# A fifth tile per unit split by rows and turned by DMA in the second pass of an attention and expert block

## The chip, the cores and the metric

The kernel runs on one core of one Trainium2 chip. The metric is the device time of one execution in microseconds, the median of repeated runs.

## The reference, cut to what matters

One transformer block on x (1024 rows of 512): a layer norm, then the sum of x, an attention and a low-rank mixture of experts, all in float32. The change lies in the attention of 32 heads, of which this is the core:

```python
scores = (jnp.einsum('bhqd,bhkd->bhqk', q_nope, k_nope) + jnp.einsum('bhqd,bhkd->bhqk', q_pe, k_pe)) * QKD ** (-0.5)
...
topk_mask = jnp.zeros((b, s, s), bool).at[bi, qi, topk_idx].set(True)
mask = topk_mask & causal
scores = jnp.where(mask[:, None], scores, -jnp.inf)
attn = jax.nn.softmax(scores, axis=-1)
out = jnp.einsum('bhqk,bhkd->bqhd', attn, v).reshape(b, s, H * VD)
return out @ o_w
```

The mask keeps, for each query, the 128 best keys of an index score among those that are not later than it.

## The kernel before

Every float32 matrix is held as two float16 parts, a high one and the rest that it leaves (the low part), and each product is three matmuls (high by high, high by low, low by high). The 1024 queries are eight tiles of 128 rows. First come the projections, the index scores and the choice of the best keys, which leave an additive mask in `bias`. The attention is then worked off in 256 steps, numbered g. Steps 0 to 127 are the first pass (query tiles 0 to 3, all heads), steps 128 to 255 the second (tiles 4 to 7). A unit is eight steps: two heads by four tiles, in the order of `ORDERS`, which is 7, 4, 6, 5 in the second pass; even steps are the unit's first head and odd ones its second. With s = g % 8, the second pass thus has tile 7 at s 0 and 1, tile 4 at s 2 and 3, tile 6 at s 4 and 5 and tile 5 at s 6 and 7. Tile t needs 128 (t + 1) keys: 1024, 640, 896 and 768 columns.

For each step TensorE computes scores into one of two psS buffers (`scores`, L731, three steps ahead), VectorE adds the mask and takes the row minimum of the negated scores (`row_max`, L1297), which moves them to one of four SBUF buffers `pr_high`, and ScalarE takes the exponential in place (`exp_step`, L1024). For the sum with the values the probabilities must lie with keys on partitions, so each 128 by 128 block is transposed. There are two ways.

On TensorE: `nc.tensor.transpose` of the float32 blocks into a bank of psT (L788), in chunks of up to four blocks; ScalarE then writes the high part (`p_hi_chunk`, L835) and VectorE the low part (`p_low_chunk`, L1075), which frees the bank. In the second pass psT has two such banks, used in turn by the chunks and by other jobs: the rotary part of the queries for the unit after next (R, at s 1, L647 to L651), their latent part (L, at s 5, the same lines), and the transpose of the unit's output (O, at s 7, L767). Each use waits until the use before it in its bank is evacuated.

By DMA: GpSimd casts the rows to float16 (`rows_lo_`, L1567), subtracts to get the low part (L1569), and SP issues one transposing DMA for both parts (`turn`, L478). The row buffers are three in the second pass, the buffers for the turned columns four. VectorE's `row_max` reuses a `pr_high` buffer of four steps ago, and waits for `t_mm` if that step went by TensorE and for `row_lo` if it went by DMA. `TURNED` lists the s that go by DMA: 1 in the first pass, and 1, 3, 5, 7 in the second. For these, the exponential is scaled by a shift of the maximum (L1302, one column).

`values` (L758) is done two steps after its step for a tile turned by TensorE and six (first pass) or four (second pass) for one turned by DMA (`LAGS`); `due` lists which come in which step, after that step's bank uses.

All orders are written out by hand, each engine in its own program. GpSimd's order in a unit of the second pass is: `rope_low` (L1547) at s 0, which waits for a cast on ScalarE; rows of s 1; rows of s 3; `rope_cos` (L1535); rows of s 5; `rope_sin` (L1540, L1542), which waits for the swap, two DMAs that exchange even and odd rows (L425, L426); rows of s 7. In each `rows_lo_` is done one step early. SP's queue in a unit is: `place` of the next unit's queries (L435, four DMAs), `turn` of s 1, `turn` of s 3, the swap, `turn` of s 5, a load of the output product's weights (L487), `turn` of s 7. ScalarE does in step g the evacuations of that step, then the exponential of step g + 2, and at s 7 `rope_hi`, the cast that `rope_low` waits for.

The lines that matter:

```python
TURNED = ((1,), (1, 3, 5, 7))

def lag(g):
    return LAGS[half_of(g)] if turns(g) else 2
```

Of the kernel before, what the change touches and what calls it, by code (L numbers as in the profile page):

```python
# [23 lines left out]
P = 128  # L24
# [31 lines left out]
STEPS = 8 * NU  # L56
AHEAD = 3
LAGS = (6, 4)
TURNED = ((1,), (1, 3, 5, 7))


def block_kernel(nc, x, wcat, wik, wiq, qbT, wkT, wvT, qpe, ow, bm, qnorm, kvnorm, rbias,
                 cosq, sinq, cosk, sink, ident_d, causal_d, out):
    with ExitStack() as ctx:
# [3 lines left out]
        def sem(name):  # L68
            return ctx.enter_context(nc.semaphore(name))
# [169 lines left out]
        s_mm = sem("s_mm"); max_done = sem("max_done"); exp_done = sem("exp_done")  # L239
        t_mm = sem("t_mm"); p_hi = sem("p_hi"); p_lo = sem("p_lo")  # L240
        av_mm = sem("av_mm"); nmax_done = sem("nmax_done")
        row_hi = sem("row_hi"); row_lo = sem("row_lo")
        landed_low = [sem(f"landed_low{j}") for j in range(4)]; landed_high = [sem(f"landed_high{j}") for j in range(4)]
        ri_done = sem("ri_done"); o_done = sem("o_done")
        ot_mm = sem("ot_mm"); ot_hi = sem("ot_hi"); ot_lo = sem("ot_lo")
# [8 lines left out]
        def unit_of(g):  # L254
            return g // 8

        def half_of(g):
            return g // (8 * NP)
# [7 lines left out]
        def tile_of(g):  # L266
            return ORDERS[half_of(g)][g % 8 // 2]

        def turns(g):
            return g % 8 in TURNED[half_of(g)]  # L270

        def chunks(g):
            return 0 if turns(g) else half_of(g) + 1

# [3 lines left out]
        BY_DMA = [g_ for g_ in range(STEPS) if turns(g_)]  # L278
        BY_PE = [g_ for g_ in range(STEPS) if not turns(g_)]
        TURN_AT = {g_: d for d, g_ in enumerate(BY_DMA)}  # L280
        FLIP_AT = {g_: d for d, g_ in enumerate(BY_PE)}
        PE_LOW = sum(half_of(g_) == 0 for g_ in BY_PE)
        DMA_LOW = len(BY_DMA) - sum(half_of(g_) for g_ in BY_DMA)
# [5 lines left out]
        def pr_of(g):  # L289
            return pr_high[:, g % 4] if half_of(g) else pr_low[:, g % 8]  # L290
# [22 lines left out]
        def landing(d):  # L313

            return (landed_low[d % 4], 16 * (d // 4 + 1)) if d < DMA_LOW else \
                (landed_high[(d - DMA_LOW) % 4], 16 * ((d - DMA_LOW) // 4 + 1))
# [3 lines left out]
        def rows_of_turn(d):  # L320
            return rows_low[d % 4] if d < DMA_LOW else rows_high[(d - DMA_LOW) % 3]
# [511 lines left out]
        def _(act):  # L833
# [182 lines left out]
            def exp_step(g):  # L1016

                kw = P * (tile_of(g) + 1)
                if turns(g):
                    act.wait_ge(nmax_done, TURN_AT[g] + 1)  # L1020
                else:
                    act.wait_ge(max_done, g + 1)
                shift = nmax_s if turns(g) else nmax
                nc.scalar.activation(pr_of(g)[:, 0:kw], pr_of(g)[:, 0:kw], ACT.Exp, bias=shift[:, g % 8:g % 8 + 1],  # L1024
                                     scale=-1.0, accum_out=rsum[:, unit_of(g) % 2, col_of(g):col_of(g) + 1]).then_inc(exp_done, 1)

            def p_hi_chunk(bank, g, c):
                w = P * min(4, tile_of(g) + 1 - 4 * c)
                f = FLIP_AT[g]
                act.wait_ge(t_mm, TCUM[g] + c + 1)  # L1030
                if c == 0 and half_of(g) == 0 and f >= 4:
                    act.wait_ge(av_mm, summed(f - 4))
                elif c == 0 and half_of(g):
                    act.wait_ge(av_mm, summed(BY_PE[f - 3 if f == PE_LOW else f - 2]))
                copy(flipped(g)[:, 0, c * CH:c * CH + w], bank[:, 0:w], PR_S).then_inc(p_hi, 1)
# [8 lines left out]
            for g in range(STEPS):  # L1044
                for use in uses_of(g):
                    what, at, c = use
                    bank = psT[BANK[use]]
                    if what == "T":
                        p_hi_chunk(bank, g, c)
                    elif what == "O":  # L1050
                        ot_evac(bank, at)
                    elif what == "V":
                        vo_hi_(bank, at)
                    elif what == "L" or half_of(g) == 0:
                        q_evac(bank, what, at, half_of(g) == 1)
                if g + AHEAD - 1 < STEPS:
                    exp_step(g + AHEAD - 1)
                if g % 8 == 7 and unit_of(g) + 2 < NU:
                    rope_hi(unit_of(g) + 2)
            ot_evac(psT[0], NU - 1)  # L1060
# [344 lines left out]
        def _(pool):  # L1405
            g = nc.gpsimd
            g.memset(eps_t, EPS).then_inc(eps_ok, 1)
            g.memset(scaled, 1.0).then_inc(ones_ok, 1)
            pool.wait_ge(ones_ok, 1)
            g.memset(scaled[:, 4:8], PR_S).then_inc(eps_ok, 1)  # L1410
            g.memset(bias[:], 0.0).then_inc(idx_init, 1)
            g.memset(qlT[:, 3, :], 0.0).then_inc(ql_zero, 1)
            pool.wait_ge(idx_init, 1)
# [143 lines left out]
            def rows_lo_(x):  # L1557
                kw, d = P * (tile_of(x) + 1), TURN_AT[x]
                if 4 <= d < DMA_LOW:
                    pool.wait_ge(*landing(d - 4))  # L1560
                elif d - DMA_LOW == 0:
                    for s_, n_ in LAST_LANDED:
                        pool.wait_ge(s_, n_)
                elif d - DMA_LOW >= 3:
                    pool.wait_ge(*landing(d - 3))
                pool.wait_ge(exp_done, x + 1)
                g.tensor_copy(rows_of_turn(d)[:, 0:kw], pr_of(x)[:, 0:kw]).then_inc(row_hi, 1)  # L1567
                pool.wait_ge(row_hi, d + 1)
                g.tensor_tensor(rows_of_turn(d)[:, kw:2 * kw], pr_of(x)[:, 0:kw], rows_of_turn(d)[:, 0:kw],  # L1569
                                ALU.subtract).then_inc(row_lo, 1)  # L1570

# [85 lines left out]
```

## Time and profile before

| | us |
|---|---|
| median of 3 runs | 866.75 |
| range of the runs | 865.97 to 867.92 |
| the profiled execution's own time | 866.68 |
| its span, first to last instruction | 864.9 |
| mean granted TensorE clock | 0.994 of full speed |

| engine | busy us | share of the span |
|---|---|---|
| TensorE matmuls | 790.0 | 91% |
| TensorE weight loads | 489.1 | 57% |
| VectorE | 658.2 | 76% |
| ScalarE | 586.3 | 68% |
| GpSimd | 559.8 | 65% |

A row of the timeline gives the start, the duration, the engine, the line, the operation, what it writes and reads and its shape; in square brackets stands how long the engine was idle before it and what ended that. Matmuls overlap their successors, so the time that TensorE spends on a group is read from its start to the start of the next group, not from its duration. PE is TensorE, PEld its weight loads, DVE VectorE, ACT ScalarE, POOL GpSimd and SPq the queue of DMA issues on SyncE.

### The profile page before, as it was taken

What the parts mean: (1) busy time and instruction counts of PE and PEld (TensorE: products, weight loads), DVE (VectorE), ACT (ScalarE), POOL (GpSimd) and SP (SyncE); (2) the same over time, 40 slices, a digit from 0 to 9 for tenths busy, and PEclk for the clock granted to TensorE, in tenths of its full rate; (3) what the DMA queues carried; (4) which work ended last, traced back from release to release, by engine and by line L of the source; (5) the groups of instructions that cost most, each with busy time, mean ns of one, the idle gap of its engine ahead of it and who ended that gap; (6) DMA issues with size and microseconds to landing.
All of it is one profiled execution on the core that took longest, in us unless ns stands there. A gap on an engine that the chain in (4) does not pass through costs nothing.

```text
span 864.9 us, 20146 instructions
## 1 busy us (share of the span) xinstructions
PE 790.0 (91%) x7432; PEld 489.1 (57%) x7432; DVE 658.2 (76%) x1558; ACT 586.3 (68%) x1325; POOL 559.8 (65%) x478
## 2 busy tenths in 40 slices
PE   4999999978767989898987999999999999999998
PEld 2556545434434555555554677767767767764443
DVE  6367688899998999999998888888887888841000
ACT  3687799979886878888886767666776666740000
POOL 3177398968885676676676788878788888640000
PEclk9999999989999999999999999999999999999999
DMA  8022211213433655655654577777688888861110
GB/s 263 26 74 74 62 55 57 67 25 96 139 109 97 161 136 148 165 135 153 158 147 116 108 152 147 152 152 140 132 147 151 144 154 145 178 129 49 49 49 24
DMA packets 185697, 100.85 MB, mean 117 GB/s; under 512 B 133632, under 2 KB 159616, under 8 KB 185600
## 3 DMA queue, kind: packets, MB, share of 16 engines
q1 hardware_dynamic: 185600, 99.57, 49.9%
q8 instruction: 59, 0.97, 0.5%
q14 instruction: 38, 0.31, 0.1%
HBM read 36.62 MB, written 6.29 MB: 50 GB/s over the span
## 4 chain that ended last, share of the span: by engine, by line
POOL 32%; PE 24%; issue 13%; DVE 12%; DMA 8%; SPq 8%; ACT 3%; POOLq 0%; DVEq 0%; ACTq 0%
PE psS L804 10%; DMA arena<-arena 7%; SPq L478 5%; POOL bias L1516 5%; POOL arena L1542 4%; POOL arena L1540 4%; PE psT L602 4%; POOL arena L1547 3%; PE psS L615 3%; DVE m L1232 3%; POOL ikT L1569 3%; POOL arena L1569 3%; DVE bias L1239 2%; POOL bias L1569 2%; SPq L425 2%
## 5 line engine op out<-in xcount | busy, mean ns | idle before, releaser
L731 PE MATMUL psS<-keyT,arena 128*128 128x512 f16 (+3 forms) x1152 | 230.1, 328 | 7.4 <-DVE small L1297 4.0
L835 ACT ACTIVATE arena<-psT 128x512 f16<-128x512 f32 (+3 forms) x344 | 162.0, 502 | 102.2 <-PE psT L788 64.2
L1297 DVE CUSTOM_DVE_ANT_0 arena<-psS,bias 128x512 f32<-128x512 f32 (+7 forms) x256 | 191.4, 751 | 36.0 <-PE psS L731 16.1
L1024 ACT ACTIVATE arena<-arena,small 128x512 f32<-128x512 f32 (+7 forms) x256 | 197.5, 774 | 29.6 <-DVE small L1297 24.0
L1075 DVE SCALAR_TENSOR_TENSOR arena<-psT,arena 128x512 f16<-128x512 f32 (+3 forms) x262 | 135.2, 536 | 24.4 <-ACT arena L835 23.9
L731 PEld LDWEIGHTS psS<-keyT,arena 128*128 128x128 f16 x1152 | 91.8, 98 | 71.8 <-issue 13.3
L615 PE MATMUL psS<-ikT,big 128*128 128x512 f16 (+3 forms) x528 | 103.8, 341 | 23.0 <-DVE bias L1165 20.9
L788 PE MATMUL psT<-ident,arena 128*128 128x128 f32 x672 | 105.2, 277 | 17.0 <-DVE arena L1075 9.5
L1516 POOL TENSOR_TENSOR bias<-arena,bias 128x768 f32<-128x768 f32 (+2 forms) x48 | 91.4, 1909 | 25.4 <-ACT arena L905 14.7
L788 PEld LDWEIGHTS psT<-ident,arena 128*128 128x128 f32 x672 | 77.3, 141 | 45.0 <-ACT arena L1024 29.1
L615 PEld LDWEIGHTS psS<-ikT,big 128*128 128x128 f16 x528 | 49.3, 100 | 72.3 <-DVE bias L1165 28.4
L1239 DVE MATCH_REPLACE8 bias<-m,bias 128x768 f32<-128x768 f32 (+4 forms) x112 | 89.9, 809 | 0.0
L1232 DVE MAX8 m<-bias 128x8 f32<-128x768 f32 (+4 forms) x112 | 87.5, 816 | 0.5
L1540 POOL TENSOR_TENSOR arena<-arena,sq 128x512 f32<-128x512 f32 x32 | 40.8, 1276 | 65.5 <-DMA arena<-arena 65.5
L758 PEld LDWEIGHTS psO<-val,arena 128*128 128x128 f16 x1728 | 66.1, 98 | 10.7 <-DVE arena L1075 1.6
L758 PE MATMUL psO<-val,arena 128*128 128x64 f16 x1728 | 69.5, 193 | 0.8 <-DVE arena L1075 0.8
L835 ACT ACTIVATE big<-psT 128x512 f16<-128x512 f32 (+1 forms) x64 | 36.2, 566 | 45.4 <-PE psT L767 32.0
L835 ACT ACTIVATE arena<-arena 128x512 f16<-128x512 f32 (+1 forms) x112 | 62.7, 591 | 0.2 <-DMA arena<-in_wiq 0.2
L1422 POOL TENSOR_TENSOR arena<-arena 128x512 f16<-128x512 f32 x32 | 37.5, 1174 | 38.4 <-ACT arena L835 38.4
L1075 DVE SCALAR_TENSOR_TENSOR big<-psT,big 128x512 f16<-128x512 f32 (+1 forms) x64 | 41.8, 653 | 26.8 <-ACT big L835 26.8
L1547 POOL TENSOR_TENSOR arena<-arena 128x512 f16<-128x512 f32 x32 | 37.1, 1160 | 37.4 <-ACT arena L835 37.2
L1165 DVE SCALAR_TENSOR_TENSOR bias<-psS,arena,bias 128x512 f32<-128x512 f32 (+3 forms) x64 | 45.1, 746 | 14.1 <-ACT psS L928 13.6
(165 smaller groups left out, 1404.1 us busy)
## 6 DMA issues: line engine op xcount, KB each, us to landing
arena<-arena SPq DMA_DIRECT2D x192, 128.0 KB, 2.4
arena<-in_wiq SPq DMA_DIRECT2D x32, 256.0 KB, 2.8
arena<-in_ow SPq DMA_DIRECT2D x16, 512.0 KB, 3.8
arena<-in_qbT SPq DMA_DIRECT2D x16, 256.0 KB, 2.5
wvo_parts<-arena SPq DMA_DIRECT2D x16, 256.0 KB, 2.2
arena<-in_qpe SPq DMA_DIRECT2D x16, 128.0 KB, 3.0
arena<-in_x SPq DMA_DIRECT2D x8, 256.0 KB, 2.9
out<-arena SPq DMA_DIRECT2D x8, 256.0 KB, 2.0
```

The source lines that it names most:

```text
L615: last = mm(bank[:, c:c + w], iq[:, a, n, t * P:(t + 1) * P], ikT[:, b, c:c + w], start=(a, b) == (0, 0), stop=(a, b) == (1, 0))
L731: last = mm(bank[:, k:k + w], Q[:, u % 2, h, a, q:q + P], keyT[:, b, h, k:k + w], start=(a, b) == (0, 0), stop=(a, b) == (1, 0))
L758: last = mm(dst, src[:, a, j * P:(j + 1) * P], val[:, b, j, :], start=j == 0 and n == 0, stop=j == nb - 1 and n == 2)
L788: last = nc.tensor.transpose(bank[:, (j % 4) * P:(j % 4 + 1) * P], pr_of(g)[:, j * P:(j + 1) * P], ident[:])
L804: mm(psS[u][:, 0:CH], big[:, a, n, ds(t * P, P)], wvo[n][:, b, :], start=n == 0 and (a, b) == (0, 0), stop=False)
L835: return nc.scalar.activation(dst, src, ACT.Copy, scale=scale)
L1024: nc.scalar.activation(pr_of(g)[:, 0:kw], pr_of(g)[:, 0:kw], ACT.Exp, bias=shift[:, g % 8:g % 8 + 1], scale=-1.0, accum_out=rsum[:, unit_o ...
L1075: return v.scalar_tensor_tensor(out=dst, in0=src, scalar=scale, in1=hi, op0=ALU.mult, op1=ALU.subtract)
L1232: v.max(m8[:, slot], bias[:, TOFF[t]:TOFF[t + 1]]).then_inc(tk_max, 1)
L1239: v.match_replace(out=row, in_to_replace=m8[:, slot], in_values=row, imm_value=TAKEN).then_inc(tk_rep, 1)
L1297: v.tensor_tensor_reduce(out=pr_of(g)[:, 0:kw], in0=bank[:, 0:kw], in1=bias[:, TOFF[t]:TOFF[t + 1]], scale=-c_s, scalar=3e38, op0=ALU.add, ...
L1516: g.tensor_tensor(row, src[:, 0:P * (t + 1)], row, ALU.add).then_inc(sum_done, 1)
```

## The change

In the second pass s 2, the first head's tile 4, joins the steps that are turned by DMA. Its five blocks are no longer transposed on TensorE, its two chunks no longer evacuated by ScalarE and VectorE, its values are summed four steps later instead of two. The cast to float16 of this one step is put on ScalarE (`rows_hi_`, in the step before it, behind the exponential of s 3), and GpSimd does only the difference, waiting for `row_cast`. Where the other rows wait for a count of `row_hi`, that count now leaves out the casts of ScalarE. The scale of the output columns follows `TURNED` (five small fills at the start in place of one).

```diff
-TURNED = ((1,), (1, 3, 5, 7))
+TURNED = ((1,), (1, 2, 3, 5, 7))
+CAST_BY_ACT = (2,)
...
+        def cast_by_act(g):
+            return half_of(g) == 1 and g % 8 in CAST_BY_ACT
...
+        HIGH_AT, cast_ = {}, [0, 0]
+        for g_ in BY_DMA:
+            cast_[cast_by_act(g_)] += 1
+            HIGH_AT[g_] = cast_[cast_by_act(g_)]
...
+            def rows_hi_(x):
+                kw, d = P * (tile_of(x) + 1), TURN_AT[x]
+                act.wait_ge(*landing(d - 3))
+                act.wait_ge(exp_done, x + 1)
+                copy(rows_of_turn(d)[:, 0:kw], pr_of(x)[:, 0:kw], 1.0).then_inc(row_cast, 1)
...
                 if g + AHEAD - 1 < STEPS:
                     exp_step(g + AHEAD - 1)
+                if g + 1 < STEPS and cast_by_act(g + 1):
+                    rows_hi_(g + 1)
...
-            g.memset(scaled[:, 4:8], PR_S).then_inc(eps_ok, 1)
+            for s_ in TURNED[1]:
+                ins = g.memset(scaled[:, col_of(s_):col_of(s_) + 1], PR_S)
+            ins.then_inc(eps_ok, 1)
...
-                pool.wait_ge(exp_done, x + 1)
-                g.tensor_copy(rows_of_turn(d)[:, 0:kw], pr_of(x)[:, 0:kw]).then_inc(row_hi, 1)
-                pool.wait_ge(row_hi, d + 1)
+                if cast_by_act(x):
+                    pool.wait_ge(row_cast, HIGH_AT[x])
+                else:
+                    pool.wait_ge(exp_done, x + 1)
+                    g.tensor_copy(rows_of_turn(d)[:, 0:kw], pr_of(x)[:, 0:kw]).then_inc(row_hi, 1)
+                    pool.wait_ge(row_hi, HIGH_AT[x])
                 g.tensor_tensor(rows_of_turn(d)[:, kw:2 * kw], pr_of(x)[:, 0:kw], rows_of_turn(d)[:, 0:kw],
                                 ALU.subtract).then_inc(row_lo, 1)
```

## Rows read from the trace of the kernel before

**Rows 1.** Windows, 650 to 700 us: busy time by engine, granted clock, DMA share.

```profile
core 0: us, PE busy (x) PEld busy (x) DVE busy (x) ACT busy (x) POOL busy (x), PEclk, DMA share, GB/s
650.00:700.00 50.00, 49.58 (x655) 35.48 (x654) 41.68 (x92) 34.29 (x71) 40.50 (x33) 1.00 0.85 148
```

**Rows 2.** Timeline, GpSimd: one unit, and three other starts of L1547.

```profile
514.46 1.16 POOL L1547 TENSOR_TENSOR arena<-arena 128x512 f16<-128x512 f32 x1 [2.49 <-ACT arena L835]
...
664.78 1.16 POOL L1547 TENSOR_TENSOR arena<-arena 128x512 f16<-128x512 f32 x1 [1.13 <-ACT arena L835]
...
667.00 2.13 POOL L1569 TENSOR_TENSOR arena<-arena 128x1024 f16<-128x1024 f32 x1
...
669.88 1.41 POOL L1569 TENSOR_TENSOR ikT<-arena,ikT 128x640 f16<-128x640 f32 x1
...
672.46 0.94 POOL L1567 CAST bias<-arena 128x896 f16<-128x896 f32 x1
...
677.18 1.27 POOL L1540 TENSOR_TENSOR arena<-arena,sq 128x512 f32<-128x512 f32 x1 [1.81 <-DMA arena<-arena]
...
683.57 1.16 POOL L1547 TENSOR_TENSOR arena<-arena 128x512 f16<-128x512 f32 x1 [1.13 <-ACT arena L835]
...
702.36 1.16 POOL L1547 TENSOR_TENSOR arena<-arena 128x512 f16<-128x512 f32 x1 [0.59 <-ACT arena L835]
...
739.93 1.16 POOL L1547 TENSOR_TENSOR arena<-arena 128x512 f16<-128x512 f32 x1 [2.43 <-ACT arena L835]
```

**Rows 3.** Waits, 500 to 760 us: us in total, times, longest us.

```profile
PEld psT L767 <- DVE arena L1075: 6.8, 14, 0.7
...
POOL arena L1547 <- ACT arena L835: 19.7, 13, 2.5
POOL arena L1540 <- DMA arena<-arena: 18.7, 13, 2.4
```

**Rows 4.** Timeline, TensorE matmuls: s 2 and s 4 of the same unit.

```profile
668.88 0.71 PE L788 MATMUL psT<-ident,arena 128*128 128x128 f32 x5
669.42 0.86 PE L758 MATMUL psT<-val,arena 128*128 128x64 f16 x24
...
673.36 0.60 PE L758 MATMUL psT<-val,arena 128*128 128x64 f16 x15
673.80 1.46 PE L731 MATMUL psS<-keyT,arena 128*128 128x512 f16 x6
675.09 0.38 PE L647 MATMUL psT<-qlT,w1hi 128*128 128x512 f16 x1
```

**Rows 5.** Timeline, VectorE, same unit: chunks of s 2, maximum of s 7, chunks of s 4.

```profile
670.39 0.88 DVE L1075 SCALAR_TENSOR_TENSOR arena<-psT,arena 128x512 f16<-128x512 f32 x2
...
672.91 0.96 DVE L1297 CUSTOM_DVE_ANT_0 arena<-psS,bias 128x768 f32<-128x768 f32 x1 [0.53 <-PE psS L731]
...
673.98 1.15 DVE L1075 SCALAR_TENSOR_TENSOR arena<-psT,arena 128x512 f16<-128x512 f32 x2
```

**Rows 6.** Timeline, ScalarE, same unit: `rope_hi` of the unit before, chunks of s 2.

```profile
664.08 0.62 ACT L835 ACTIVATE arena<-arena 128x512 f16<-128x512 f32 x1
...
669.51 0.77 ACT L835 ACTIVATE arena<-psT 128x512 f16<-128x512 f32 x2 [2.23 <-PE psT L788]
```

**Rows 7.** Timeline, SP's queue: three issues of the same unit, and a long one elsewhere.

```profile
614.94 2.50 SPq L478 DMA_TRANSPOSE arena<-ikT  x1
...
669.16 1.33 SPq L478 DMA_TRANSPOSE arena<-arena  x1
671.31 1.38 SPq L478 DMA_TRANSPOSE arena<-ikT  x1
672.79 1.03 SPq L425 DMA_DIRECT2D arena<-arena  x1
```

**Rows 8.** Line L478, whole span: issue times of one kind in ns, time to landing.

```profile
L478 SPq DMA_TRANSPOSE arena<-arena x29: 1246/1440/2885, 296.8 to 762.6; - x29
...
DMA to landing us min/median/max: 3.1/4.0/6.1
```

More of the change, by code:

```diff
@@ L241, in block_kernel @@
         av_mm = sem("av_mm"); nmax_done = sem("nmax_done")
-        row_hi = sem("row_hi"); row_lo = sem("row_lo")
+        row_hi = sem("row_hi"); row_cast = sem("row_cast"); row_lo = sem("row_lo")
         landed_low = [sem(f"landed_low{j}") for j in range(4)]; landed_high = [sem(f"landed_high{j}") for j in range(4)]
```

## The prediction

> **What bounds the kernel now.** First the windows view: in a stretch inside the second pass TensorE is busy 49.58 of 50 us, at a granted clock of 1.00 throughout, against 40.50 for GpSimd and 41.68 for VectorE [rows 1]. Everything the change touches lies in this pass, which repeats one unit of eight steps sixteen times; one unit takes 683.57 - 664.78 = 18.79 us, read from two successive starts of the same GpSimd instruction [rows 2]. I name the steps s0 to s7 and the heads' tiles likewise: s0, s2, s4, s6 are the first head's tiles 7, 4, 6, 5, and s1, s3, s5, s7 the second head's, which already go by DMA.
>
> Then the table of waits. TensorE shows one regular wait, at the output transpose of step 7 (L767) for VectorE: 6.8 us over 14 units [rows 3]. So a unit is TensorE's own work with a few tenths of air. But GpSimd is not as free as its 81% looks. It waits in two places per unit, 1.5 us for ScalarE before L1547 and 1.4 us for the swap DMA before L1540 [rows 3]. Its remaining work and the swap form a ring that needs nothing from TensorE: the rows of s1 (L1569), the transposes by DMA, the swap queued behind them on SP, L1540, L1542, the rows of s7, L1547, and the next unit's s1. The only air in that ring is the wait for ScalarE at L1547. It differs from unit to unit; the thirteen values in order of time are 2.49, 1.97, 2.51, 1.93, 1.04, 1.20, 1.66, 0.67, 1.13, 1.13, 0.59, 0.98, 2.43, together 19.73 us (the first, the smallest and the last are in [rows 2], the total in [rows 3]).
>
> **TensorE: what goes.** Five transposes of s2 leave each unit. From their start to the next group's start is 669.42 - 668.88 = 0.54 us [rows 4]. Their two bank uses leave the ring of psT, which has no price of its own. The values of s2 (0.44 us, 673.80 - 673.36) move from step 4 to step 6, between the transposes of s6 and the output transpose, so that the latter no longer waits: 6.8/14 is 0.49 us of weight-load idle [rows 3], of which I count 0.3, since matmuls in flight cover a part. What they leave behind in step 4 is late next: the latent job of step 5 needs its bank, and so VectorE's low part of s4.
>
> **That next wait, worked out.** VectorE's row maximum of s7 reuses the buffer of s3 and so waits until GpSimd has split s3. In the unit shown GpSimd starts L1547 at 664.78 because ScalarE was done then, and splits s3 at 669.88 + 1.41 = 671.29 [rows 2]. The new difference of s2 stands ahead of it, 1.41 us by the equal instruction of s3, so 672.70. TensorE would let the row maximum start at 672.91 - 0.54 = 672.37; it starts at about 672.75 instead. From there to the low part is 673.98 - 672.91 = 1.07 us, and its first chunk takes about 0.7 of the 1.15 us pair [rows 5], so the bank is free at 674.55. TensorE arrives at 675.09 - 0.54 - 0.44 = 674.11 [rows 4] and waits 0.45. The unit as TensorE sees it, when GpSimd is no later than ScalarE lets it be, is 18.79 - 0.54 - 0.3 + 0.45 = 18.4 us. This is a floor, not the forecast.
>
> **ScalarE and VectorE.** ScalarE loses the two high chunks of s2 (the pair 0.77 us [rows 6]) and gains one cast of 640 columns from SBUF. The nearest row is the 512-column cast of L835, 0.62 us, so about 0.78 [rows 6]: no net cost. It is queued behind the exponential of s3 and ahead of that of s4. ScalarE idles 2.23 us right after, and GpSimd wants the cast only after the difference of s1, 669.13, so nobody waits for it; were that cover gone, 0.78 us would fall on the exponential of s4. Its wait for a landing three turns back concerns s5 of the unit before. VectorE loses the two low chunks, 0.88 us [rows 5], and gains a shift of the maximum, one instruction on one column, which can't cost more than the chunks it stands for; I count nothing. Neither engine is on the path except where said. The start-up's four additional fills of one column run on GpSimd in the first microseconds, hidden by the loads of the input; uncovered they would cost, once, far under 4 x 0.94 us, the shortest GpSimd row shown here, which is 896 columns wide [rows 2].
>
> **GpSimd and SP: what is added.** GpSimd's own sum grows by 1.41 us. SP gets one more transpose of a 640-column tile, between those of s1 and s3, and behind both stands the swap that L1540 waits for. In the unit shown SP issues s1 at 669.16, s3 at 671.31 and the swap at 672.79, and L1540 starts at 677.18, 8.05 us after s1 was ready [rows 2, 7]. How much later does the swap land? From below: s3 itself is ready 1.4 us later, since GpSimd did s2 first. From above: SP works on the three transposes back to back, and a 640-column one has held it for 1.38 us here and 2.50 us at 614.94 [rows 7], which with the gap between issues makes 2.55. I take 1.7, nearer to the shorter: after s1 (1.3 to 2.9 us on SP, start to landing 3.1 to 6.1 [rows 8]) the queue is usually still busy when s2 is ready, so its occupancy counts, but the 2.5 us values are the rarer ones. This shift is the term I know least. The reuse of the row buffers adds a wait of its own: the cast of s5 on GpSimd now waits for the landing of s1, at worst 6.1 us after issue [rows 8], and GpSimd arrives 672.46 + 1.41 - 669.16 = 4.7 us after it. That is 0 to 1.4 us, and it is hidden by the wait for the swap, which lands later still; without this cover it would come on top. Behind SP's new wait stand only s3, the swap and s5; place and product loads come after those, and the values of s5 are summed a whole lag of four steps later.
>
> **The sum.** The ring of GpSimd then needs 18.79 - w + 1.7, where w is the old wait at L1547, and a unit takes this or 18.4, whichever is longer. The seven units with w from 0.59 to 1.20 (sum 6.74): 7 x 20.49 - 6.74 = 136.69 against 131.53, so +5.2 us. The other six give 18.4, 18.52, 18.4, 18.56, 18.83 and 18.4, together 111.1 against 112.7, so -1.6. The first unit is about even, and the last two, which have no swap, gain 0.54 each: -1.1. In all +2.4 on the profiled 866.68, which is 0.07 below the median of the runs: **869.1 us**, 0.3% slower.
>
> **Rivals.** (a) *The transfer is hidden*: SP and the DMA engines take s2 while GpSimd splits s3, and only GpSimd's 1.4 us shifts the swap. For it: s1 and s3 were issued 2.15 us apart with 1.33 on SP, a hole of 0.8 [rows 7]. Against: in other units there is no hole. Then the seven late units give 7 x 20.19 - 6.74 = 134.6 (+3.1), the others 110.5 (-2.2), with the edges -0.2: 866.5 us, no change. The Trainium skill, "DMA: Bandwidth & Descriptors", section "Latency and other measured facts", gives 261 GB/s for a DMA transpose; the 327,680 bytes of s2 would by it be an estimated 1.26 us, under GpSimd's time, and the sum would be this rival's. The rows of SP, 1.38 to 2.50 us, do not agree with so short a time. (b) *TensorE stays the bound*: at L1540 the wait for the swap absorbs s2. The two waits of GpSimd add up to 2.95 us per unit (18.7 + 19.7 over 13, [rows 3]), so the wait for the swap runs from 0.4 to 2.4 us under one and the same order of SP's queue. If what stretches it in the seven late units is not the transposes ahead but something that passes at its own time, a swap issued later lands when it did before: GpSimd, ready 1.81 us early in the unit shown, is then still 0.4 us early. Thirteen units fall to 18.4, 13 x -0.39 - 1.1 = -6.2: 860.5 us, faster. It decides as long as the shift in the late units stays under about 0.6 us. For it: that spread of 2 us, and TensorE busy 49.58 of 50 against 40.50 [rows 1]; against: the order of SP's queue, in which the swap comes after three transposes. (c) *The queue backs up*: the transposes hold SP for 2.55 us more in each unit, late units 7 x 21.34 - 6.74 = 142.6 (+11.1), the others 115.05 (+2.3), edges -1.1: 879 us. It decides from a shift of about 2 us on.
>
> **How the numbers follow.** Forecast 0.40, (a) 0.25, (b) 0.27, (c) 0.08. The range 860 to 877 leaves out most of (c) and the lower part of (b). Faster by over 0.2% (1.7 us, about what a measurement can tell from no change) is (b) and a little of (a), 0.29; within it 0.25; slower, the forecast and (c), 0.46. Because both signs are likely: the forecast's own range is 866.5 to 874.
>
> **What would show it.** In the profile after, L1547's wait for ScalarE should be gone in about half the units and L1540's wait for the swap about as long as before or longer; VectorE should wait for GpSimd before the row maximum of s7, and TensorE before L647 of step 5. The unit should be near 19.0 us on average. If L1547 still waits for ScalarE in every unit, (b) is right; a unit above 19.5 us speaks for (c). I am wrong if the swap's landing does not move with the number of transposes ahead of it.

## The result, and the profile after

The changed kernel takes 879.41 us (median of 4 runs, 877.92 to 881.47), the kernel before 867.34 us beside it (4 runs, 865.97 to 869.63): a ratio of 1.0139, interval 1.0119 to 1.0158. It is 12 us slower, where 2.4 us were forecast. The profiled execution's span is 879.4 us against 864.9, so the trace has 14.5 us to account for: the one profiled is the slowest of its four.

Lines of the code have moved: L1547 (`rope_low`) is now L1565, L1540 and L1542 (`rope_sin`) L1558 and L1560, L1567 and L1569 (cast and difference of a row tile) L1588 and L1590, L478 (`turn`) L486, L425 and L426 (the swap) L433 and L434, L435 (`place`) L443, L1297 (`row_max`) L1313, L1320 (the scale of the sums' reciprocals) L1336, L1075 (`p_low_chunk`) L1091, L788 L796, L835 L843 and L647 to L651 (R and L) L655 to L659.

The windows view of the stretch of [rows 1], same columns:

```profile
650.00:700.00 50.00, 43.47 (x546) 29.20 (x545) 36.07 (x77) 31.13 (x62) 41.08 (x33) 0.97 0.70 139
```

TensorE was busy 49.58 of these 50 us and now is 43.47; GpSimd hardly changes, 40.50 to 41.08. These 50 us hold the longest units; from 500 to 750 us the same view has TensorE busy 248.19 us before and 232.67 now. The pass is no longer bound by TensorE's own work. Between the first and the last start of `rope_low`, units that all took 18.78 to 18.80 us now take from 18.69 to 21.13. In order of time the thirteen that [rows 2] answers to are 18.78, 19.74, 18.73, 18.69, 20.04, 19.90, 19.65, 21.06, 21.11, 21.13, 19.65, 19.11, 18.70: mean 19.71, together 12.0 us more than before. The rest of the 14.5 is at the edges: the one unit ahead of these takes 0.37 more and begins 0.55 earlier, and the stretch from the last `rope_low` to the end, 125.0 us before (864.9 - 739.93), is 127.6.

One of the long units on GpSimd, in the timeline, answering to [rows 2]; `rope_low` stands at both ends, L1590 on 128x1024 is s 1, the first 128x640 s 2, the second s 3:

```profile
652.09 1.15 POOL L1565 TENSOR_TENSOR arena<-arena 128x512 f16<-128x512 f32 x1
...
654.30 2.13 POOL L1590 TENSOR_TENSOR bias<-arena,bias 128x1024 f16<-128x1024 f32 x1
656.40 1.40 POOL L1590 TENSOR_TENSOR arena<-arena 128x640 f16<-128x640 f32 x1
...
658.54 1.40 POOL L1590 TENSOR_TENSOR ikT<-arena,ikT 128x640 f16<-128x640 f32 x1
...
662.01 0.93 POOL L1588 CAST bias<-arena 128x896 f16<-128x896 f32 x1 [0.84 <-DMA arena<-bias]
...
668.01 1.28 POOL L1558 TENSOR_TENSOR arena<-arena,sq 128x512 f32<-128x512 f32 x1 [3.09 <-DMA arena<-arena]
...
671.61 1.64 POOL L1590 TENSOR_TENSOR arena<-arena 128x768 f16<-128x768 f32 x1
673.20 1.15 POOL L1565 TENSOR_TENSOR arena<-arena 128x512 f16<-128x512 f32 x1
```

`rope_low` no longer waits for ScalarE at either end; GpSimd waits 3.09 us for the swap instead, and 0.84 us for the landing of the turn of s 1 before it may cast s 5. From the end of the s 1 difference, 656.43, to `rope_sin` are 11.58 us; in the unit of [rows 2] it was 8.05. SP's queue in this unit, answering to [rows 7]:

```profile
653.68 3.71 SPq L443 DMA_DIRECT2D arena<-arena  x4
657.48 2.12 SPq L486 DMA_TRANSPOSE arena<-bias  x1
659.69 1.69 SPq L486 DMA_TRANSPOSE arena<-arena  x1
661.48 1.49 SPq L486 DMA_TRANSPOSE arena<-ikT  x1
663.06 0.69 SPq L433 DMA_DIRECT2D arena<-arena  x1
```

The three transposes follow each other without the hole of [rows 7], and `place` runs until 657.39, so that s 1, ready at 656.43, is taken a microsecond late. What this does to TensorE, in two rows of the timeline: VectorE's row maximum of s 3 of the next unit waits for the buffer that GpSimd's difference of s 7 (671.61, above) reads, and R at step 1 waits behind VectorE:

```profile
673.28 0.82 DVE L1313 CUSTOM_DVE_ANT_0 arena<-psS,bias 128x640 f32<-128x640 f32 x1 [3.63 <-POOL arena L1590]
```

```profile
674.95 0.39 PE L655 MATMUL psT<-qlT,w1hi 128*128 128x512 f16 x1 [2.88 <-DVE arena L1091]
```

After that idle stretch the granted clock is at its lower level, 1.2 of 2.4 GHz, for 3.41 us, by the windows view. In 500 to 755 us of the kernel before it was 1.00 throughout.

```profile
676.06:679.47 3.41, 3.41 (x30) 2.08 (x29) 1.04 (x3) 1.13 (x2) 3.41 (x3) 0.50 0.83 174
```

The waits of the second pass, 500 to 775 us, columns as in [rows 3] (us in total, times, longest):

```profile
POOL arena L1558 <- DMA arena<-arena: 21.9, 13, 3.1
...
PE psT L655 <- DVE arena L1091: 11.9, 12, 2.9
...
PE psT L796 <- DVE arena L1091: 5.3, 5, 1.2
...
POOL arena L1588 <- DMA arena<-arena: 4.4, 3, 2.9
...
POOL arena L1565 <- ACT arena L843: 3.5, 3, 1.8
```

The wait for ScalarE went from 19.7 us in 13 units to 3.5 in 3. TensorE, which had one regular wait of half a microsecond a unit [rows 3], now has 17 us of waits for VectorE.

### The profile page after: what moved, and what is told of

Read it like the earlier page. It is cut to its first block, busy times and chain, and to the rows that moved or that the text cites. A ratio compares the mean times of both kernels' runs of the same rounds, so it can differ in the third digit from the quotient of the medians.

```text
span 879.4 us, 20006 instructions
## 1 busy us (share of the span) xinstructions
PE 786.9 (89%) x7352; PEld 478.0 (54%) x7352; DVE 656.7 (75%) x1542; ACT 588.6 (67%) x1309; POOL 580.6 (66%) x498
## 4 chain that ended last, share of the span: by engine, by line
PE 26%; POOL 23%; DVE 22%; issue 13%; DMA 6%; ACT 5%; SPq 5%; POOLq 0%; DVEq 0%; ACTq 0%
PE psS L812 9%; DVE m L1248 5%; POOL bias L1534 5%; DMA arena<-arena 5%; DVE arena L1313 4%; SPq L486 4%; DVE bias L1255 4%; PE psT L610 4%; POOL bias L1590 3%; DVE arena L1091 3%; POOL arena L1590 3%; PE psS L623 3%; ACT arena L843 3%; POOL ikT L1590 2%; DVE bias L1181 2%
## 5 line engine op out<-in xcount | busy, mean ns | idle before, releaser
L1313 DVE CUSTOM_DVE_ANT_0 arena<-psS,bias 128x512 f32<-128x512 f32 (+7 forms) x256 | 191.8, 752 | 60.2 <-PE psS L739 27.0
L843 ACT ACTIVATE arena<-psT 128x512 f16<-128x512 f32 (+4 forms) x312 | 150.1, 509 | 74.0 <-PE psT L796 39.1
L1091 DVE SCALAR_TENSOR_TENSOR arena<-psT,arena 128x512 f16<-128x512 f32 (+3 forms) x230 | 121.0, 544 | 20.0 <-ACT arena L843 19.6
L796 PE MATMUL psT<-ident,arena 128*128 128x128 f32 x592 | 95.6, 279 | 22.9 <-DVE arena L1091 15.7
L796 PEld LDWEIGHTS psT<-ident,arena 128*128 128x128 f32 x592 | 67.3, 141 | 50.8 <-ACT arena L1032 30.2
L1558 POOL TENSOR_TENSOR arena<-arena,sq 128x512 f32<-128x512 f32 x32 | 40.8, 1276 | 69.0 <-DMA arena<-arena 69.0
L843 ACT ACTIVATE big<-psT 128x512 f16<-128x512 f32 (+1 forms) x64 | 36.1, 565 | 50.0 <-PE psT L775 36.6
L843 ACT ACTIVATE arena<-arena 128x512 f16<-128x512 f32 (+2 forms) x118 | 67.1, 598 | 1.6 <-POOL arena L1560 1.2
L1440 POOL TENSOR_TENSOR arena<-arena 128x512 f16<-128x512 f32 x32 | 37.5, 1174 | 38.1 <-ACT arena L843 38.1
L1091 DVE SCALAR_TENSOR_TENSOR big<-psT,big 128x512 f16<-128x512 f32 (+1 forms) x64 | 41.8, 653 | 22.3 <-ACT big L843 22.2
L1590 POOL TENSOR_TENSOR arena<-arena 128x640 f16<-128x640 f32 (+4 forms) x35 | 54.7, 1564 | 2.4
L1181 DVE SCALAR_TENSOR_TENSOR bias<-psS,arena,bias 128x512 f32<-128x512 f32 (+3 forms) x64 | 45.1, 746 | 13.9 <-ACT psS L936 13.4
```

The lines of the kernel that those rows point to most:

```text
L796: last = nc.tensor.transpose(bank[:, (j % 4) * P:(j % 4 + 1) * P], pr_of(g)[:, j * P:(j + 1) * P], ident[:])
L843: return nc.scalar.activation(dst, src, ACT.Copy, scale=scale)
L1091: return v.scalar_tensor_tensor(out=dst, in0=src, scalar=scale, in1=hi, op0=ALU.mult, op1=ALU.subtract)
L1313: v.tensor_tensor_reduce(out=pr_of(g)[:, 0:kw], in0=bank[:, 0:kw], in1=bias[:, TOFF[t]:TOFF[t + 1]], scale=-c_s, scalar=3e38, op0=ALU.add, ...
```

## The experiments

Theory at the start: the ring of the prediction, from the split of s 1 over SP's queue and the swap to the next `rope_low`, is all of it. The rivals: SP's time for the transfer ahead of the swap does not matter and GpSimd's added difference sets the ring, or something outside the ring costs. The runs are told in order, since the theory changed after the first. Ratios are to the kernel before on the same chip, whose median was 866.6 to 867.4 us.

### The swap ahead of the transposes of s 2 and s 3

Edit, in SP's program:

```diff
+                if s == 2 and u + 2 < NU:
+                    swap(u + 2)
                 if s and turns(g):
                     turn(g)
-                if s == 3 and u + 2 < NU:
-                    swap(u + 2)
```

> The changed kernel, but on SP the swap of each unit is issued ahead of the transposes of s2 and s3 instead of behind them; nothing else moves. Theory (the ring): GpSimd, SP and the swap form the bound, and the swap lands late because it stands behind three transposes; moved ahead of two of them (about 2 x 1.5 us of SP and 3.1 us of transfers) the wait of 1.7 us on average at L1558 goes, the ring falls to GpSimd's own 17.2 us plus small waits, and TensorE with its one new wait (18.4 us per unit) binds again: 858 to 864 us, faster than both kernels. Rival 1 (load of the DMA engines): with one more transposing DMA per unit everything lands later whatever the order, since the engines have no idle time left between the unit's DMAs: 874 to 880 us. Rival 2 (ScalarE's cast delays the exponentials, and the swap is only a symptom): 877 to 881 us.

Measured: 878.46 us, ratio 1.0124 (1.0090 to 1.0157). The 858 to 864 us expected were missed: the ring was gone, and nothing clear of the spread of the runs was gained. The time is the one that rival 1 gave, the load of the DMA engines; the run with both edits below has the same transfers at 864.57 us, so that is not the reason. GpSimd's `rope_low` in the timeline waits for ScalarE again, as it should without the ring, but in nearly every unit as long as in the airiest ones of the kernel before [rows 2]:

```profile
651.30 1.16 POOL L1565 TENSOR_TENSOR arena<-arena 128x512 f16<-128x512 f32 x1 [2.51 <-ACT arena L843]
...
670.95 1.16 POOL L1565 TENSOR_TENSOR arena<-arena 128x512 f16<-128x512 f32 x1 [2.51 <-ACT arena L843]
```

The unit is 670.95 - 651.30 = 19.65 us, and eleven of the thirteen are. So there is a second loop, one that did not show while the first was there. Its place came from one line of VectorE, the product of the sums' reciprocals with their scale. By the view of that line over the whole span (min/median/max in ns), in the kernel before, the changed one and this one:

```profile
L1320 DVE TENSOR_TENSOR small<-small x16: 166/166/292, 506.2 to 770.4; 128x8 f32<-128x8 f32 x16
```

```profile
L1336 DVE TENSOR_TENSOR small<-small x16: 166/424/1774, 505.8 to 784.4; 128x8 f32<-128x8 f32 x16
```

```profile
L1336 DVE TENSOR_TENSOR small<-small x16: 166/1698/1709, 505.8 to 780.3; 128x8 f32<-128x8 f32 x16
```

Eight columns that take 0.17 us take 1.70. In the two units of this kernel that took 18.3 us it took 0.17 and 0.38. What runs beside it, VectorE and GpSimd in the timeline of this kernel:

```profile
661.56 1.70 DVE L1336 TENSOR_TENSOR small<-small 128x8 f32<-128x8 f32 x1
```

```profile
661.35 1.89 POOL L1590 TENSOR_TENSOR bias<-arena,bias 128x896 f16<-128x896 f32 x1
```

It ends at 663.26, the difference of s 5 at 663.24. In the kernel before the pair meets too, at 637.68, but there the difference is nearly done (635.89 + 1.90 = 637.79) and the product still takes 0.17:

```profile
637.68 0.17 DVE L1320 TENSOR_TENSOR small<-small 128x8 f32<-128x8 f32 x1
```

```profile
635.89 1.90 POOL L1569 TENSOR_TENSOR arena<-arena 128x896 f16<-128x896 f32 x1
```

So the tiny instruction on VectorE does not finish until GpSimd's does, if that began first. A cast holds it too: in the changed kernel the product at 662.52 ends at 662.96, the cast of s 5 shown above at 662.94.

```profile
662.52 0.44 DVE L1336 TENSOR_TENSOR small<-small 128x8 f32<-128x8 f32 x1
```

From `rope_low` to the start of the s 5 difference are 10.05 us here (661.35 - 651.30) and 8.70 in the unit of the kernel before that is shown (635.89 - 627.19); the product starts 10.26 and 10.49 us after `rope_low`. So the 1.41 us of GpSimd ahead of s 5 have pushed the difference right onto it. VectorE's next low parts come later by the same, and TensorE waits for a bank: 12.6 us in 11 of the units before L796, where the kernel before had no such row.

The Trainium skill, "SBUF — State Buffer", section "Who interferes with whom", says that a VectorE instruction with two inputs in SBUF contends with a GpSimd instruction that reads SBUF, that the lock is exclusive and the order of issue decides who blocks, and that a VectorE instruction with at most one SBUF input, outside the two-port modes, does not contend. The rows above agree with the first half; the next runs try the second.

### The same order of SP's queue in the kernel before

The same edit on the kernel before, where no product is held up.

> The kernel before, with the same reordering alone: the swap ahead of the transpose of s3. Theory (the ring): here TensorE binds and the ring has 1.5 us of air per unit, so an earlier swap only lengthens GpSimd's wait for ScalarE at L1547: 864 to 868 us, no change that can be measured. Rival (the ring already costs the kernel before something in its late units): 860 to 863 us.

Measured: 867.13 us, ratio 1.0010 (0.9997 to 1.0023), units of 18.79. As expected: without s 2 the ring has air, and where the swap stands costs nothing.

### A short transposing DMA for s 2, a short difference for s 2

Of the changed kernel's s 2, the DMA moves 256 of 1280 columns, or GpSimd's difference covers 128 of 640; the rest is left out:

```diff
-                sp.dma_start_transpose(cols_of_turn(d)[:, 0:2 * nb * P].rearrange("p (j q) -> p j q", q=P),
-                                       rows_of_turn(d)[:, 0:2 * nb * P]).then_inc(landing(d)[0], 16)
+                nt = 2 if cast_by_act(g) else 2 * nb
+                sp.dma_start_transpose(cols_of_turn(d)[:, 0:nt * P].rearrange("p (j q) -> p j q", q=P),
+                                       rows_of_turn(d)[:, 0:nt * P]).then_inc(landing(d)[0], 16)
```

```diff
-                g.tensor_tensor(rows_of_turn(d)[:, kw:2 * kw], pr_of(x)[:, 0:kw], rows_of_turn(d)[:, 0:kw],
+                dw = P if cast_by_act(x) else kw
+                g.tensor_tensor(rows_of_turn(d)[:, kw:kw + dw], pr_of(x)[:, 0:dw], rows_of_turn(d)[:, 0:dw],
                                 ALU.subtract).then_inc(row_lo, 1)
```

> The changed kernel, but the transposing DMA of s2 moves two of its ten blocks (256 of 1280 columns); the other eight are left out, and the sums of s2 read what stood there. GpSimd's difference and ScalarE's cast stay. Theory (the transfer in front of the swap is the price): 1.25 us of transfer per unit go, so up to 1.25 x 13 = 16 us less, bounded by the 1.4 us of GpSimd that stay: 865 to 870 us. Rival (GpSimd's added 1.4 us is the price, the transfer is hidden behind it): 876 to 880 us.

> The changed kernel, but GpSimd's difference for s2 covers 128 of 640 columns; the rest of that low part is left out, the DMA carries what stood there. About 1.0 us of GpSimd per unit go. Theory (the transfers and SP's queue in front of the swap are the price, and GpSimd waits at L1558 anyway): s3 is ready earlier but its DMA stands behind that of s2, so GpSimd only waits longer: 874 to 879 us. Rival (GpSimd's added work is the price): 13 x 1.0 us less, 865 to 868 us.

Measured: the short transfer 876.58 us, ratio 1.0109 (1.0083 to 1.0134); the short difference 879.76 us, ratio 1.0143 (1.0111 to 1.0175). The first lies where its rival had it (GpSimd's difference as the price), the second 0.8 us above the theory's range. Neither tells much alone, since the second loop is in both. In the first it takes over where the ring lets go, and the product's median rises from 0.42 us to 0.97:

```profile
L1337 DVE TENSOR_TENSOR small<-small x16: 166/968/1807, 506.2 to 778.2; 128x8 f32<-128x8 f32 x16
```

In the second the microsecond saved on GpSimd comes back as waits for the landing of s 1 before the cast of s 5 (9.7 + 7.0 + 6.5 us, the table of waits of GpSimd, 500 to 775 us; in the changed kernel the three are 4.4 + 3.6 + 2.3):

```profile
POOL arena L1588 <- DMA arena<-arena: 9.7, 5, 3.8
POOL ikT L1588 <- DMA arena<-ikT: 7.0, 5, 1.9
POOL bias L1588 <- DMA arena<-bias: 6.5, 4, 2.0
```

### The scale written column by column

The product with two inputs in SBUF is replaced by one-column instructions that multiply by a constant, as the first pass has them (the count that later waits use, `ri_before`, follows):

```diff
-                if u < NP:
-                    for s in TURNED[0]:
-                        at = rinv[:, col_of(s):col_of(s) + 1]
-                        v.tensor_scalar(at, at, PR_S, None, ALU.mult).then_inc(ri_done, 1)
-                else:
-                    v.tensor_tensor(rinv, rinv, scaled, ALU.mult).then_inc(ri_done, 1)
+                for s in TURNED[u // NP]:
+                    at = rinv[:, col_of(s):col_of(s) + 1]
+                    v.tensor_scalar(at, at, PR_S, None, ALU.mult).then_inc(ri_done, 1)
```

> The changed kernel, but the scaling of the eight reciprocals (L1336, VectorE, both inputs in SBUF) is done by five instructions on one column each, with one tensor input. Theory (second loop: L1336 does not start while GpSimd's difference of s5 runs, and took up to 1.77 us instead of 0.17 in six of the sixteen units): these units lose 1.2 to 1.6 us less, but the ring through the swap still binds them at some 19 to 20 us, so only part comes back: 870 to 876 us. Rival (the ring alone, L1336 only waits where VectorE had time): 877 to 881 us.

Measured: 875.72 us, ratio 1.0091 (1.0071 to 1.0111): 3.7 us off the changed kernel, as expected. What is left is the ring alone: units of 19.30 on average, and `rope_low` waits for nothing in any of the thirteen. The same edit on the kernel before:

> The kernel before with the scaling by column alone (four columns). There the instruction took 0.17 us in nearly all units (0.29 at most). Theory: nothing to gain, four small instructions for one, 866 to 868.5 us. Rival (the scaling by column is faster in itself, whatever GpSimd does): 860 to 864 us.

Measured: 867.55 us, ratio 1.0001 (0.9990 to 1.0011). It gains nothing where nothing is held up, so the 3.7 us are the collision and not the cheaper form.

### Both edits

The swap ahead, and the scale by column.

> The swap issued early on SP and the scaling by column together. Theory (two loops, each of which hides the other: with the swap early alone eleven units stood at 19.64 us with L1336 at 1.70, and the two with L1336 at 0.17 or 0.38 took 18.3): with both gone every unit takes 18.3 us, fourteen units x 1.3 us less than with the early swap alone: 859 to 863 us, faster than the kernel before by 0.5 to 0.9%. Rival (something else late in those units, L1336 only shows it): 874 to 879 us.

Measured: 864.57 us, ratio 0.9969 (0.9956 to 0.9982), faster than the kernel before, if 1.6 us above the 859 to 863 expected. Every one of the thirteen units takes 18.33 to 18.35 us. One edit alone gave 1.0 us (within the spread of the runs), the other 3.7; both give 14.8. This is what two loops do that hide each other. `rope_low` in the timeline (L1562 here), with a short wait for ScalarE as the floor demands:

```profile
641.78 1.16 POOL L1562 TENSOR_TENSOR arena<-arena 128x512 f16<-128x512 f32 x1 [1.20 <-ACT arena L843]
...
660.12 1.16 POOL L1562 TENSOR_TENSOR arena<-arena 128x512 f16<-128x512 f32 x1 [1.19 <-ACT arena L843]
```

And the scale beside the difference of s 5: five instructions in 0.40 us, starting 0.21 us into the 1.89 us of GpSimd, not held up. This agrees with the second half of what the Trainium skill states, as far as these one-column instructions show it; which mode they run in no run here shows.

```profile
652.04 0.40 DVE L1333 TENSOR_SCALAR small<-small 128x1 f32<-128x1 f32 x5
```

```profile
651.83 1.89 POOL L1587 TENSOR_TENSOR bias<-arena,bias 128x896 f16<-128x896 f32 x1
```

The 13 x 0.45 us gained are 5.9; the end gives 4.1 of it back: from the last `rope_low` to the end of the span are 129.1 us (862.6 - 733.46) instead of 125.0. Of this 1.7 us are a stretch at the lower clock that the profiled execution of the kernel before does not have there (the run after next shows it). For the rest: in the last two units, which have no swap, no R and no L, TensorE comes to the values before the columns have landed (there is another such wait, of 1.6 us); the row of TensorE just ahead of the closing products:

```profile
764.73 0.61 PE L766 MATMUL psO<-val,arena 128*128 128x64 f16 x15 [1.29 <-DMA arena<-ikT]
```

### Both edits, and the cast of s 2 on GpSimd

```diff
-CAST_BY_ACT = (2,)
+CAST_BY_ACT = ()
```

> As the run with the early swap and the scaling by column, but the cast of s2 goes to GpSimd instead of ScalarE (0.8 us more per unit there, 0.73 less on ScalarE). Theory (with the swap early GpSimd still has 2.5 us of air per unit, but the rows of s3 come 0.8 us later, and VectorE's maximum of s7 waits for them, then TensorE): 0.5 to 0.8 us per unit more than with the cast on ScalarE, 867 to 875 us. Rival (GpSimd's air covers it): as with the cast on ScalarE, 859 to 863 us.

Measured: 874.42 us, ratio 1.0080 (1.0060 to 1.0101), units of 19.12. The cast is on the path if GpSimd does it, in the timeline right before the difference of s 2, and the unit grows by 0.78 us:

```profile
655.10 0.72 POOL L1585 CAST arena<-arena 128x640 f16<-128x640 f32 x1
655.90 1.40 POOL L1587 TENSOR_TENSOR arena<-arena 128x640 f16<-128x640 f32 x1
```

Its place on ScalarE, which the prediction priced at nothing, is worth 0.78 us a unit.

### Both edits, s 2 by DMA except in the last two units

```diff
+        def turned_of(u):
+            return [s_ for s_ in TURNED[u // NP] if u < NU - 2 or s_ not in CAST_BY_ACT]
...
-            return g % 8 in TURNED[half_of(g)]
+            return g % 8 in turned_of(unit_of(g))
```

> The swap early and the scaling by column, and s2 goes by DMA only in the units that have a swap (the last two of the second pass turn it on TensorE as the kernel before does). Theory (the fourteen units gain 0.45 us each, and the last two lose about 2.5 us, since their TensorE work is too short to cover the landings): 861 to 863.5 us, 0.4 to 0.7% under the kernel before. Rival (the loss at the end lies in the half clock after the last unit, 1.7 us, and not in the landings): as with s2 turned in all units, 864 to 866 us.

Measured: 863.16 us (6 runs), ratio 0.9943 (0.9926 to 0.9961): the lowest of all, though the interval overlaps with that of both edits alone, and faster than both kernels. From the last `rope_low` to the end are now 126.7 us (861.4 - 734.61): 2.4 of the 4.1 us come back, and the two waits of 1.6 and 1.3 us for landings are gone. The other 1.7 are the clock. After the last unit TensorE waits 2.01 us for VectorE in both kernels; the group of twelve matmuls behind that wait then takes 2.76 us in the kernel before and 4.45 here, with the granted clock at its lower level, 0.50:

```profile
795.43 2.76 PE L804 MATMUL psS<-w1hi,big 128*128 128x512 f16 x12 [2.01 <-DVE arena L1394]
```

```profile
790.21 4.45 PE L815 MATMUL psS<-w1hi,big 128*128 128x512 f16 x12 [2.01 <-DVE arena L1410]
```

```profile
790.50:793.91 3.41, 3.41 (x10) 1.23 (x9) 0.25 (x1) 0.00 (x0) 0.00 (x0) 0.50 0.76 224
```

It need not be a price of the change: the kernel before with the swap early and the one with the scale by column, whose last two units are those of the kernel before, have the same stretch and take 126.7 us (865.3 - 738.65 and 866.4 - 739.68) where the kernel before took 125.0. Why some executions have it and others not is open.

### The ring alone: its transfer, its difference

The two short forms again, on the kernel with the scale by column, where the product is not held up.

> The changed kernel with the scaling by column, so that only the ring through the swap binds, and the transposing DMA of s2 moves two of its ten blocks; the other eight are left out. The swap stays behind it. Theory (the ring's price is transfer time ahead of the swap): 1.25 us per unit less than with the scaling by column alone, down to TensorE's 18.34 us: 863 to 869 us. Rival (its price is one more DMA in SP's queue, whatever it moves): 873 to 876 us.

> The changed kernel with the scaling by column, and GpSimd's difference for s2 covers 128 of 640 columns (1.0 us less per unit); the rest of that low part is left out. Theory (in the ring the transfers stand one behind another, so s3 being ready earlier changes nothing): 873 to 877 us. Rival (GpSimd's added work lengthens the ring): 863 to 868 us.

Measured: the short transfer 870.24 us, ratio 1.0036 (1.0022 to 1.0051), 5.5 us less than with the whole one; the short difference 875.87 us, ratio 1.0090 (1.0070 to 1.0110), no change. So the price of the ring is the transposing DMA on the way to the swap, not GpSimd's difference. The wait for the swap, from the same table as above, halves with the short transfer (the scale by column alone, L1555, then the short transfer, L1556):

```profile
POOL arena L1555 <- DMA arena<-arena: 20.5, 13, 3.0
```

```profile
POOL arena L1556 <- DMA arena<-arena: 11.1, 11, 2.1
```

It is not all of it: the unit comes down to a mean of 18.75 us, not to 18.34, and 870.24 us lie between the ranges of theory (863 to 869) and rival (873 to 876). Moving a fifth of the blocks shortens SP's time for the issue of s 2 only from 1.86 to 1.50 us on average, so most of SP's time for it goes with the DMA as such and not with what it moves.

## Why the prediction was right and wrong

**Direction and mechanism: right.** The ring GpSimd, SP, swap, GpSimd is there, and `rope_low`'s wait for ScalarE has gone, in ten of thirteen units where about half were forecast. Rivals (a) and (b) fall: with s 2's transfer shortened the time comes down by 5.5 us, so the transfer is not hidden; and the swap lands later when more transposes stand ahead of it. A swap put ahead of s 2 and s 3 takes the ring away. Rival (c) gave nearly the measured time, by a shift of 2.55 us and nothing else; that was luck, since the shift was smaller and the rest came from elsewhere.

**The shift, the term of 1.7 us: mis-sized.** From the end of the s 1 difference to `rope_sin`, over the thirteen units, the mean is 7.67 us before, 9.88 in the changed kernel and 9.74 with the scale by column: a shift of 2.1 to 2.2 us. With 2.07 the prediction's own sum gives 18.79 - 1.52 + 2.07 = 19.34 us for the mean unit (1.52 is the old wait, 19.73 / 13); the kernel with the scale by column, in which only the ring is left, has 19.30. Once `rope_low` waits for nothing this is bookkeeping: it says that the rest of GpSimd's unit did not change. Where the missing 0.4 us lie: issue to issue, s 1 to swap, I had counted one more transpose with its gap. But the transpose of s 1 itself holds SP 2.50 us on average where it was 2.05 before (why, no run shows), and once the ring is tight SP comes to s 1 late, because `place` is still being issued (the 1.05 us of the unit above; 0.2 on average). The prediction had `place` only behind the swap, where nobody waits for it, and not ahead of the s 1 that follows. The forecast's units had a mean of 19.06 us (247.8 / 13), so the ring alone is 0.24 us a unit over it: 3.1 us in thirteen.

**VectorE, 0.88 us lost and nothing gained, and neither engine on the path: failed.** That GpSimd's later s 5 difference would meet an instruction of VectorE with two inputs in SBUF was not weighed at all, although both rows were in the trace of before, touching at 637.68. The prediction put this at nothing. Worth 3.7 us as the difference of two medians (879.41 - 875.72), and, with the ring removed, 13.9 (878.46 - 864.57).

**The edges, -1.1 us: wrong in sign.** They came out at +2.4 (0.37 - 0.55 + 2.6; neither of the two profiled executions has the half-clock stretch at its end). I had given the last two units 0.54 us each, because TensorE loses five transposes there too. But these units are the shortest of the pass, and the values of a tile turned by DMA must wait for its landing (3.1 to 6.3 us after issue in the changed kernel); a lag of four steps that covers this in a full unit does not cover it there. That makes 3.5 us. Together the three terms, two read from traces and one from medians, are 3.1 + 3.7 + 3.5 = 10.3 us, and 879.41 lies 10.3 above 869.1. That it closes to the tenth is chance: between the two profiled executions the scale by column is worth 5.5 us (879.4 - 873.9), the first of them with the half-clock stretch below and the other without.

**The floor of 18.4 us: right as a number.** With both loops out of the way every unit takes 18.34. The wait before L of step 5, 0.45 us in the prediction, is there in that run at 0.2, so another term was 0.2 too low and the two made up for each other, by luck; which one I have not traced:

```profile
596.49 0.39 PE L655 MATMUL psT<-qlT,w1hi 128*128 128x512 f16 x1 [0.21 <-DVE arena L1091]
```

In the changed kernel itself TensorE's longest waits stand elsewhere, before R of step 1 (2.88 us above): the rows of s 7, held behind the swap, are late for the row maximum of the next s 3, which I had not followed.

**The landing before the cast of s 5, "hidden": half right.** It showed, 0.84 us in the unit above, yet the swap that follows lands later still, so it costs nothing there. The short differences show the cover working: the time saved turns into this wait, and the total stays.

**ScalarE: right.** Its cast was put at 0.78 us and takes 0.72, and nobody waits for it:

```profile
654.05 0.72 ACT L843 ACTIVATE arena<-arena 128x640 f16<-128x640 f32 x1
```

**The clock: not forecast.** The half-clock stretch after the longest stall of TensorE is 3.41 us, so it can cost at most half of that, 1.7 us. It lies inside the last of the three longest units, which takes 21.13 us where the two ahead of it, at full clock, take 21.06 and 21.11; the `rope_low` at its end, alone of the three, waits for ScalarE, 1.58 us. Two profiled spans can differ by such stretches alone, as the end of the run without s 2 in the last two units shows.

## What to carry to other kernels

Price a transfer added to a queue by everything that the queue already holds ahead of a tight consumer, and issue that consumer's transfer first: here the same work went from 1.4% slower to 0.6% faster by the order of a queue, the form of a tiny instruction, and leaving the last two units alone. When work on GpSimd moves in time, list VectorE's instructions with two inputs in SBUF beside its new place; such a meeting shows as a longer duration, not as a wait. When one cause is removed and nothing is gained, look for a second loop that was idle behind the first before dropping the theory, and remove both.

## What the runs showed of the hardware

An instruction of VectorE on eight columns, with both inputs in SBUF, takes 0.17 us alone and up to 1.77 us in the changed kernel when GpSimd's difference is under way: it ends with it, to 0.02 us, and a GpSimd cast holds it in the same way. The longest in the changed kernel, VectorE and GpSimd in the timeline:

```profile
601.92 1.77 DVE L1336 TENSOR_TENSOR small<-small 128x8 f32<-128x8 f32 x1
```

```profile
601.79 1.88 POOL L1590 TENSOR_TENSOR bias<-arena,bias 128x896 f16<-128x896 f32 x1
```

I had not expected that this, under a tenth of a unit, could hold a whole kernel in a stable slower rhythm: with the swap moved, the units were 18.3 or 19.65 us and nothing between. As I read the waits, the late VectorE delays ScalarE, `rope_low` and with it the next unit's difference by the same amount; no run tests that step by itself. And the transposing DMA of one and the same tile, s 1 in the changed kernel, held SP for 1.58 to 3.41 us.
